# Layernorm scales from a power of -0.5 on POOL in place of ACT's square root and DVE's reciprocal

## The edit

ACT now adds epsilon to the scaled variance (Identity in place of Sqrt), POOL raises the result to -0.5 with a tensor of one column that is broadcast, and DVE waits for POOL. POOL's eight new instructions stand in fixed places of its list. The name `std` remains for the tile that now holds variance plus epsilon. The final row layernorm (n = 4) keeps its square root and reciprocal.

```diff
@@ POOL
             nc.gpsimd.memset(eps[:, :], EPS).then_inc(eps_ready, 1)
+            nc.gpsimd.memset(power[:, :], -0.5).then_inc(power_ready, 1)
+            pool.wait_ge(power_ready, 1)
             pool.wait_ge(v_full, VNUM["spec_m", 1] + 1)
             nc.gpsimd.memset(vals, 0.0).then_inc(vals_zero, 1)
 
+            def raise_variance(n, h):
+                pool.wait_ge(a_read, ANUM["var", n, h] + 1)
+                nc.gpsimd.tensor_tensor(rstd[:, h, :], std[:, h, :], power[:, :].to_broadcast([P, HALF]), ALU.pow).then_inc(raised, 1)
+
+            raise_variance(0, 0)
+            raise_variance(0, 1)
             for h in range(2):
                 for m in range(DB):
                     pool.wait_ge(k_products, 2 * h + m + 1)
...
                 nc.gpsimd.tensor_tensor(p4, p4, rden[0:n, u % 2, :].unsqueeze(2).to_broadcast([n, 4, n]), ALU.mult
                                         ).then_inc(probs_normal, 1)
+            raise_variance(1, 0)
             pool.wait_ge(v_full, VNUM["biases",] + 1)
 
             for k in range(IB):
                 nc.gpsimd.tensor_scalar(fcw[:, k, :], fcw[:, k, :], vcol("ln_g", k), None, ALU.mult
                                         ).then_inc(fc_folded, 1)
 
+            raise_variance(2, 0)
+            raise_variance(1, 1)
+            raise_variance(2, 1)
             for h in range(2):
+                if h:
+                    raise_variance(3, 0)
                 for m in range(1, IB):
                     pool.wait_ge(v_read, VNUM["conv", h, m] + 1)
...
                 nc.gpsimd.tensor_tensor(sq[:, h, 0:2, :], sq[:, h, 0:2, :], sq[:, h, 2:4, :], ALU.add
                                         ).then_inc(squares_summed, 1)
 
+            raise_variance(3, 1)
             nc.gpsimd.memset(xs[:, SUBTILES:SUBTILES + 2, :], 0.0).then_inc(pad_zero, 1)
@@ ACT
             def deviation(n, h, blocks):
-                nc.scalar.activation(std[:, h, :], take(("var", n, h))[:, 0:HALF], ACT.Sqrt, bias=eps[:, :],
+                nc.scalar.activation(std[:, h, :], take(("var", n, h))[:, 0:HALF], ACT.Identity, bias=eps[:, :],
                                      scale=D / (blocks * P)).then_inc(a_read, 1)
@@ DVE
             def inverse(n, h):
 
-                dve.wait_ge(a_read, ANUM["var", n, h] + 1)
-                then(nc.vector.reciprocal(rstd[:, h, :], std[:, h, :]))
+                dve.wait_ge(raised, NORMS.index((n, h)) + 1)
```

More of the change, by code:

```diff
@@ L240, in vit_tower_kernel @@
         eps = sb("eps", [P, 1])
+        power = sb("power", [P, 1])
         spa = sb("spa", [P, 2, DB, D])
@@ L313, in vit_tower_kernel @@
         xn_ready = sem("xn_ready")
+        raised = sem("raised")
+        power_ready = sem("power_ready")
         k_products = sem("k_products")
```

## The program it belongs to

```python
def _layernorm(x, axis=-1, eps=1e-05):
    m = jnp.mean(x, axis=axis, keepdims=True)
    v = jnp.var(x, axis=axis, keepdims=True)
    return (x - m) / jnp.sqrt(v + eps)
...
h = _L0_tok_ref(x, ...)
h = h + _L0_attn_ref(_layernorm(h), ...)
h = h + _L0_ffn_ref(_layernorm(h), ...)
h = h + _L1_attn_ref(_layernorm(h), ...)   # has (x - m) * rsqrt(v + EPS) * g + b inside
h = h + _L1_ffn_ref(_layernorm(h), ...)
```

## Baseline

| | |
|---|---|
| time, median of 3 runs | 347.1 us (343.57 to 348.95) |
| time of the profiled execution | 344.97 us |
| its span | 343.2 us |
| busy share PE, DVE, ACT, POOL | 88%, 55%, 37%, 33% |
| chain of waits, share of the span | PE 77%, DVE 11%, issue 3%, POOL 3%, DMA 2%, ACT 2% |
| of it DVE's reciprocal, L1160 | 3% |
| reciprocal, L1160: all eight | 16.0 us busy, 1999 ns each |

### Profiler output for the unedited kernel

One profiled execution on the slowest core, in us unless ns is written; L12 is line 12 of the kernel. 1 busy time (PEld: TensorE's weight loads), 2 busy tenths in 40 slices (PEclk: granted clock), 3 DMA queues, 4 the chain that ended last, 5 costly groups with the idle time before them and its releaser, 6 DMA issues.

```text
span 343.2 us, 9003 instructions
## 1 busy us (share of the span) xinstructions
PE 301.3 (88%) x3115; PEld 200.2 (58%) x3115; DVE 189.1 (55%) x461; ACT 127.7 (37%) x372; POOL 113.0 (33%) x124
## 2 busy tenths in 40 slices
PE   4999899999999999999998847999999999998500
PEld 3767576766666677777777643555555555554300
DVE  0202959688873774534341564666667666665430
ACT  1014076687775135024432501333434433333000
POOL 0000213434456000204100037777777772000550
PEclk9999999699999999999998555999999999999555
DMA  7998000000008980000048201797978789620250
GB/s 242 377 411 302 2 0 1 2 1 2 2 1 301 400 295 2 0 0 0 2 159 317 84 9 29 243 359 263 303 268 278 215 291 329 226 89 22 55 151 10
DMA packets 25595, 51.83 MB, mean 151 GB/s; under 512 B 9201, under 2 KB 14223, under 8 KB 25311
## 3 DMA queue, kind: packets, MB, share of 16 engines
q1 hardware_dynamic: 22974, 48.06, 39.4%
q0 software_dynamic: 2592, 3.38, 3.9%
HBM read 46.26 MB, written 5.18 MB: 150 GB/s over the span
## 4 chain that ended last, share of the span: by engine, by line
PE 77%; DVE 11%; issue 3%; POOL 3%; DMA 2%; ACT 2%; SPq 0%; DVEq 0%; ACTq 0%; POOLq 0%
PE bank L552 23%; PE bank L900 15%; PE bank L918 13%; PE bank L666 5%; PE bank L704 3%; DVE rstd L1160 3%; PE bank L690 3%; PE bank L595 3%; POOL mid L518 2%; PE bank L782 2%; PE bank L663 2%; PE bank L908 2%; PE bank L785 1%; PE bank L889 1%; DMA mid<-in_spec_c 1%
## 5 line engine op out<-in xcount | busy, mean ns | idle before, releaser
L500 POOL DMA_INDIRECT front<-x_rows,source x66 | 63.6, 963 | 53.9 <-DVEq L1412 34.1
L900 PE MATMUL bank<-wexp,keym 128*32 128x256 f32 x592 | 41.0, 395 | 3.2 <-DVE bias L1446 1.1
L552 PE MATMUL bank<-flows,front 128*128 128x296 f32 x144 | 38.9, 416 | 2.4 <-DVE rot L1203 1.1
L918 PE MATMUL bank<-wexp,keym 128*32 128x256 f32 x592 | 39.9, 386 | 0.0
L1126 ACT ACTIVATE keym<-keym 128x256 f32<-128x256 f32 x52 | 21.7, 417 | 45.9 <-DVE keym L1458 41.7
L552 PEld LDWEIGHTS bank<-flows,front 128*128 128x128 f32 x144 | 26.8, 190 | 12.5 <-DVE rot L1203 1.6
L1432 DVE STREAM_TRANSPOSE keym<-keym 128x64 f32<-128x64 f32 x53 | 13.0, 246 | 31.1 <-PE bank L900 21.3
L900 PEld LDWEIGHTS bank<-wexp,keym 128*32 128x32 f32 x592 | 17.5, 111 | 21.5 <-DVE keym L1455 7.9
L469 POOL TENSOR_TENSOR mid<-mid,rden 111x444 f32<-111x444 f32 (+1 forms) x24 | 20.3, 844 | 25.1 <-DVE rden L1244 25.0
L1458 DVE TENSOR_TENSOR keym<-keym,bias 128x256 f32<-128x256 f32 x52 | 22.2, 427 | 7.4 <-DVE keym L1455 0.2
L1438 DVE COPY keym<-bank 128x256 f32<-128x256 f32 x53 | 22.1, 418 | 1.6 <-PE bank L918 1.6
(11 more groups left out here) (185 smaller groups left out, 523.3 us busy)
## 6 DMA issues: line engine op xcount, KB each, us to landing
wexp<-in_experts SPq DMA_DIRECT2D x12, 2048.0 KB
front<-in_experts SPq DMA_DIRECT2D x2, 2048.0 KB, 9.1
mid<-in_experts SPq DMA_DIRECT2D x2, 2048.0 KB, 8.4
slot_rows<-zerot SPq DMA_DIRECT2D x1, 2176.0 KB, 23.3
mid<-in_patches SPq DMA_DIRECT2D x2, 888.0 KB, 9.2
slot_rows<-flows SPq DMA_DIRECT2D x53, 32.0 KB
front<-x_rows,source POOLq DMA_INDIRECT x66, 6.2
front<-in_inproj_w SPq DMA_DIRECT2D x1, 1024.0 KB
```

Source lines behind the costliest of these rows:

```text
L500: nc.gpsimd.indirect_dma_start(out=xs[:, n, :], out_offset=None, in_=x_chunks, in_offset=bass.IndirectOffsetOnAxis(source[:, n:n + 1], 0)) ...
L552: mm = nc.tensor.matmul(dst, l, r, start=k == 0, stop=k == len(pairs) - 1)
L900: mm = nc.tensor.matmul(up_bank[j * SUB:(j + 1) * SUB, 0:CH], xsT_now[:, k * SUB:(k + 1) * SUB], w1[:, k, j * CH:(j + 1) * CH], start=k == ...
L918: mm = nc.tensor.matmul(part_bank[j * SUB:(j + 1) * SUB, 0:D], hidT[:, m * SUB:(m + 1) * SUB], w2[:, m, :], start=x == 0, stop=x == HB // ...
```

## Expected

The prediction took short stages and matmuls waiting at layernorms for the scale as the bound. With 5 us a power, the norms' terms summed to 20.7 us, so 347 became about 367 us, between 346 and 400.

## On the chip

New time over old: 2.093, so slower.

The changed kernel takes 723.46 us (722.71 to 724.84) beside 346.27 us (343.57 to 348.95) for the kernel before, the median of four runs each: a ratio of 2.093, with an interval of 2.085 to 2.102. The forecast was 367 us, at most 400.

The account below looks back on a forecast made before the run.

Parts of the forecast that it names:

- the size of the power: Each of POOL's eight layernorm powers was estimated at six POOL additions of 0.81 us, 5 us.
- outer cases: A layernorm power on POOL at an addition's 0.81 us gives 344 us; at 10 us, about 405 us.
- What bounds the kernel: At a layernorm the next matmuls mostly wait for variance, square root, reciprocal, first use; DVE's reciprocal is 3%, about 10 us.
- further point: At norm (3,0) POOL also holds up the residual sums; result at 163 in place of 160.00, +2.2 us after slack.
- terms for eight powers: First layernorm +9.6 us, (1,0) +2.9, (2,0) and (1,1) together +3, (2,1) +2, (3,0) +2.2, (3,1) +1: sum 20.7.
- the last three norms: Norm (2,1) +2 us, as three banks buffer TensorE; (3,0) +2.2 after slack; (3,1) +1.
- The first layernorm: POOL clears a tile until 38.81 us, then raises both halves until 48.8; rotation begins at 49.6, not 39.96: +9.6 us.
- best case: Power costs about an addition, 0.81 us: first norm loses 1.3 us, middle ones win about 4 from DVE's relief; 344 us.

## Afterwards

### Why the prediction was wrong

**The main cause.** A power of 128 x 296 numbers takes 47.55 us on POOL, and all eight stand on the path that sets the end: 380.4 us of the 720.9 us span. With a product by one in the power's place, every other step of the change kept and the square root and reciprocal put back on ACT and DVE, the kernel took 352.1 us. So the price of this one operation makes the loss, not that the work went to POOL.

**The step that failed is the size of the power.** The prediction had no row with a power. It took DVE's reciprocal, about four times DVE's product, assumed that a power needs more steps still, and from that put a power at six POOL additions, 5 us, with 0.81 and 10 us as its outer cases. Measured, it is 47.55 / 0.81 = 59 additions, nearly ten times the estimate. How much longer DVE takes for one operation than for another said nothing here on how much longer POOL takes for a third. That also spoiled the range: its upper end of 400 us lay just below the 405 us that the prediction gave for a power of 10 us, and no row supported 10 us as a bound on the power. That the kernel would be slower was forecast rightly, but by some 20 us where it was 377.

**The price goes by the column.** With the powers cut to 148 of 296 columns each took 23.94 us and the kernel 541.5 us; with each power split into two instructions of 148 columns the sum stayed nearly the same (382.7 us) and so did the time, 725.5 us. That is 159.5 ns for a column of 128 partitions and about 0.3 us for an instruction. The product by one on POOL took 676 / 296 = 2.3 ns a column and the addition 812 / 296 = 2.7 ns, the instruction's own share included; the power, at 160.6 ns in the same count, takes 70 times the product. Under "Elementwise — side-by-side cycle accounting" the Trainium skill's GPSIMD Engine Reference gives POOL 4497 ns for an addition of 2048 columns, from which an estimate is 2.2 ns a column. The trace is close to that for the product, a quarter above it for the addition, and far from it for the power: that estimate does not carry over from an addition to a power.

**What bounds the kernel there was read rightly.** The prediction said that around the layernorms the next matmuls mostly wait for the scale, so that a longer scale is paid for. It is, almost in full: 182 us came back when 188.9 us of power was taken away. Its further point, that one of the last powers also holds up POOL's residual sums, shows too: behind the power that ends at 485.30 us POOL does three sums of 0.8 us one after another, and only at 488.04 us does TensorE go on. The prediction's terms for eight powers, each microsecond beyond 5 us counted once for each, give 346.3 + 20.7 + 8 x (47.55 - 5) = 707 us at the measured price, 16 us short of what was measured. (Its own 405 us for a power of 10 us grows a little less, by 7.6 us for each microsecond.) Of the 16 us some four lie in the waits: it counted +2, +2.2 and +1 us for the last three norms, where a power of 5 us is 3 us longer than the reciprocal, and there each power is seen whole on the path; and it had the first power start 0.4 us early. The other twelve are work outside the powers that took longer, which it had at nothing.

**The first layernorm.** The prediction said that POOL raises only once it has cleared a tile, until 38.81 us. In the changed kernel the first power starts at 39.23 us, where the first reciprocal had started at 34.19. This is the larger part of what the move to POOL costs by itself: with the product in place of the power the span was 6.3 us longer than before, and there the first reciprocal started 5.7 us later than before.

**The gain that was hoped for from DVE's relief did not show.** The prediction had a best case in which the power costs an addition and relieves DVE of 2.00 us a norm, 344 us. The relief is there (DVE's busy time fell from 189.1 to 173.3 us), but it is nothing beside a power that ends 45 us after the reciprocal would have. With the product in the power's place DVE still did its reciprocals (189.1 us busy), so what the relief is worth with a short operation on POOL was not measured.

**A smaller part.** Outside the powers the stretches of work grew as well, by 7.5 us between them and 4.7 us behind the last. Much of that is TensorE at a lower clock after idling. In the first 95 us of power the granted clock was 0.52, that is near 1.2 GHz, and twelve matmuls that had run in 3.23 us took 5.94 us after an idle time of 51.17 us; these twelve ran beside the second power and cost nothing, but behind the later powers the matmuls stand on the path. Windows of the changed kernel (stretch, busy time of PE, PEld, DVE, ACT, POOL, granted clock, DMA):

```profile
39.30:134.00 94.70, 5.94 (x12) 3.83 (x12) 1.60 (x2) 0.00 (x0) 94.70 (x2) 0.52 0.00 0
134.00:205.00 71.00, 68.36 (x446) 47.97 (x447) 53.14 (x124) 45.59 (x152) 25.99 (x30) 0.90 0.06 19
209.50:256.00 46.50, 1.67 (x7) 0.95 (x5) 0.00 (x0) 0.00 (x0) 46.50 (x1) 0.58 0.31 116
```

Between, in attention with steady work, the clock is back at 0.90. The third stretch shows besides that DVE and ACT did nothing during a power of the usual length, so it is not their work that makes it long. The stretch from the scale of (1, 0) to the next variance, first in the kernel before and then in the changed one:

```profile
114.18:121.26 7.08, 6.29 (x25) 4.31 (x24) 4.29 (x8) 1.24 (x3) 0.00 (x0) 1.00 1.02 399
```

```profile
256.36:265.19 8.83, 7.72 (x24) 5.53 (x25) 4.29 (x8) 1.28 (x3) 3.68 (x4) 0.74 0.00 0
```

It grew by 1.75 us, and the chain of waits has 20 matmuls in it that took 7.11 us where they had taken 5.41. The two other short stretches, before (2, 1) and before (3, 1), grew by 2.23 and 2.06 us, with the granted clock at 0.68 and 0.71 where it had been 1.00. Together the three are 6.0 of the 7.5 us. Behind the last power, eight matmuls took 4.25 us where eight of the same line had taken 2.00. How much of what remains of the 12 us is the clock was not separated.

### What to carry to other kernels

An operation that no row of the profile shows has no price. Here neither another operation of that engine nor the same kind of work on another engine bounded it; a range that rests on such a ratio must be wide, or the operation measured alone first. Work moved to an idle engine is not free where the next stage waits for it (here 182 of 188.9 us counted), so the operation's own time on the new engine comes ahead of all questions of overlap. Here the move with a short product, and the reciprocal kept on DVE, costs 1.9%; the move with the power costs 109%.

### What was not expected of the hardware

POOL's power takes 159.5 ns for each column of 128 partitions, 70 times its product (2.3 ns), and the same within 37 ns for eight different sets of values; the exponent was -0.5 in all of them. TensorE comes back slower after a power's 40 to 51 us of idling: 12 matmuls in 5.94 us in place of 3.23 after the first.
